# The first layer norm by halves of the tokens, the first weight piece in two parts, and the weights' low parts and flag sums spread otherwise over the engines

**Trace summary.** The page is one execution under the profiler, slowest core; times in us unless marked ns, Lnnn a source line. Parts: engine busy times, 40 slices in busy tenths (PEclk is TensorE's granted clock), DMA queues, the critical chain, the costliest instruction groups (busy, mean ns, idle before and its releaser), DMA issues.

```text
span 176.7 us, 4177 instructions; the slowest of 8 cores (175.0 to 176.7 us)
## 1 busy us (share of the span) xinstructions
PE 165.1 (93%) x1642; PEld 140.2 (79%) x1642; DVE 123.7 (70%) x259; ACT 120.0 (68%) x238; POOL 67.8 (38%) x68
## 2 busy tenths in 40 slices
PE   6889999999999989999899999999999999979991
PEld 6878778888778767878688889988998888968991
DVE  0899999999566959846959776746488586348222
ACT  3168769697957599577998366359962169677870
POOL 2446699999557405034300000003330145354330
PEclk9999999999999999999999999999999999999999
DMA  5899920000000000000354403402300000000101
GB/s 110 219 306 306 354 93 0 0 2 0 4 0 0 0 0 0 4 0 4 84 128 105 107 7 88 99 0 49 79 0 4 0 6 0 0 0 0 33 2 33
DMA packets 7204, 9.83 MB, mean 56 GB/s; under 512 B 912, under 2 KB 4624, under 8 KB 7184
## 3 DMA queue, kind: packets, MB, share of 16 engines
q1 hardware_dynamic: 7184, 9.55, 19.9%
HBM read 6.11 MB, written 0.26 MB: 36 GB/s over the span
## 4 chain that ended last, share of the span: by engine, by line
PE 67%; DVE 13%; ACT 9%; issue 4%; DMA 2%; POOL 2%; ACTq 0%
PE banks L651 20%; PE banks L604 11%; PE banks L618 8%; PE banks L739 6%; PE banks L597 6%; PE banks L782 4%; PE banks L800 4%; PE banks L821 3%; DMA x_tok<-in_x_prefix 2%; PE banks L706 2%; PE banks L592 1%; DVE nh L1205 1%; PE banks L675 1%; POOL ee L1522 1%; ACT ee L1008 1%
## 5 line engine op out<-in xcount | busy, mean ns | idle before, releaser
L1515 POOL TENSOR_TENSOR alB<-fullAB,ahB 128x512 fp32r<-128x512 f32 x12 | 18.5, 1556 | 6.2 <-ACT ahB L995 4.5
L1515 POOL TENSOR_TENSOR alA<-fullAB,ahA 128x512 fp32r<-128x512 f32 x10 | 17.9, 1809 | 3.5 <-DVE ahA L1272 2.1
L1008 ACT ACTIVATE ee<-banks 128x512 f32<-128x512 f32 x24 | 14.6, 610 | 6.8 <-PE banks L604 4.7
L994 ACT ACTIVATE fullAB<-banks,sc 128x512 f32<-128x512 f32 x16 | 11.1, 691 | 6.4 <-PE banks L651 6.4
L1317 DVE SCALAR_TENSOR_TENSOR kt<-ee,rr 128x512 f32<-128x512 f32 x16 | 10.7, 688 | 5.2 <-ACT rr L1010 5.2
L604 PE MATMUL banks<-wah,nh 128*128 128x512 f32 x32 | 13.2, 414 | 0.5 <-DVE nl L1207 0.3
L739 PEld LDWEIGHTS banks<-vt,kt 64*64 64x64 f32 (+1 forms) x352 | 11.6, 135 | 2.5 <-issue 1.8
L739 PE MATMUL banks<-vt,kt 64*64 64x65 f32 (+1 forms) x352 | 12.9, 221 | 0.3 <-ACT vs L1035 0.3
L1515 POOL TENSOR_TENSOR alL<-fullLR,ahL 128x256 fp32r<-128x256 f32 x12 | 8.8, 731 | 11.5 <-ACT ahL L995 9.0
L1503 POOL TENSOR_TENSOR root_fL<-spread_fL,power 128x2 f32<-128x2 f32 x1 | 0.7, 725 | 32.4 <-DVE spread_fL L1183 32.4
L651 PE MATMUL banks<-ahB,wh 128*128 128x512 f32 x32 | 12.9, 403 | 0.2 <-POOL alB L1515 0.2
(11 more groups left out here) (215 smaller groups left out, 503.2 us busy)
## 6 DMA issues: line engine op xcount, KB each, us to landing
vs<-vt SPq DMA_DIRECT2D x16, 130.0 KB, 2.4
w_raw<-in_ternary SPq DMA_DIRECT2D x4, 512.0 KB, 9.2
a_raw<-in_attn SPq DMA_DIRECT2D x4, 512.0 KB, 13.9
w_raw<-in_ternary SPq DMA_DIRECT2D x3, 256.0 KB, 6.3
qo<-qf SPq DMA_DIRECT2D x3, 256.0 KB, 3.2
f_raw<-in_plain SPq DMA_DIRECT2D x1, 512.0 KB, 15.8
x_tok<-in_x_prefix SPq DMA_DIRECT2D x1, 256.0 KB, 4.1
x_tok<-in_x_own SPq DMA_DIRECT2D x1, 256.0 KB, 4.5
```

The source lines that it names most:

```text
L994: nc.scalar.activation(kept_full(job), src, ACT.Gelu, **scale).then_inc(*step("gelu_full", job))
L1008: nc.scalar.activation(ee[k % NE][:, :], bank(job), ACT.Exp).then_inc(*step("exp", job))
L1515: nc.gpsimd.tensor_tensor(al[U][dst(kind)][:, m, :], kept_full(job), ah[U][dst(kind)][:, m, :].bitcast(F32), ALU.subtract).then_inc(*step( ...
```

**Starting point.**

| what | value |
|---|---|
| median of 3 runs | 178.41 us |
| the profiled execution | 178.52 us, span 176.7 us (slowest of 8 cores; others from 175.0) |
| TensorE matmul busy | 165.1 us (93%) |
| VectorE busy | 123.7 us (70%) |
| ScalarE busy | 120.0 us (68%) |
| GpSimd busy | 67.8 us (38%) |
| chain that ended last | PE 67%, DVE 13%, ACT 9%, issue 4%, DMA 2%, POOL 2% |

**Reference program.**

```python
def ffn(x):                        # weights are -1, 0 or 1, each output column has a scale s
    h = silu(x @ w1.T * w1_s) * (x @ w2.T * w2_s)      # 128 -> 512, twice
    h = gelu(h @ h1.T * h1_s)                          # 512 -> 512
    h = gelu(h @ h2.T * h2_s)                          # 512 -> 512
    return h @ w3.T * w3_s                             # 512 -> 128
x = x + 0.5 * ffn(layernorm(x))                        # the change acts here
z = layernorm(x)
a = z + linear_attention(layernorm(z, ln1_g, ln1_b))   # causal, phi = elu + 1, 16 heads of 64
b = a + gelu(layernorm(a, ln2_g, ln2_b) @ Wf1) @ Wf2
x = x + b
x = x + 0.5 * ffn(layernorm(x))
```

**Patch.**

- x_prefix is loaded in two transfers of 256 tokens, and x_own only after the first weight piece. The host lays x out by partitions (1 KB or 2 KB in a row for each partition, 512 bytes before), and the output likewise.
- The first weight piece (512 columns, two tiles) is cut into two pieces of 256 columns; there are eight pieces now, renumbered.
- Norm A runs in two halves on every engine, each with a bank, a root and a semaphore of its own; tile 0 of A's first layer is multiplied in halves of 256 columns (`first_in_halves`).
- The statistics of unit B move behind norm A on VectorE; norm B stands behind tile 2 of A instead of tile 1, and its transposes use bank 6.
- The high part of old piece 1 (new piece 2) stays on ScalarE, its low part moves from GpSimd to VectorE.
- VectorE summed two pieces of 1024 columns (the second half of H1 and the second half of H2) and ScalarE the other two; now VectorE sums only the second half of H2, and ScalarE three pieces of 1024 columns.
- VectorE's list between norm A and the branch is in another order; the scales half1, half12 and s3 come behind unit B's gates.
- The throwaway transposes before norm A go from 38 and 8 to 22, 3 and 3.

```diff
-    PIECES = [(0, FH), (FH, H1), (H1, H1 + 2 * FH), (H1 + 2 * FH, H2), (H2, H2 + 2 * FH), (H2 + 2 * FH, W3), (W3, WCOLS)]
+    PIECES = [(0, FH // 2), (FH // 2, FH), (FH, H1), (H1, H1 + 2 * FH), (H1 + 2 * FH, H2), (H2, H2 + 2 * FH), (H2 + 2 * FH, W3), (W3, WCOLS)]
     NPC = len(PIECES)
...
-        place_norm("A", 6)
-        place_first("A", (0, 1))
-        place_norm("B", 7)
-        place_first("A", (2, 3))
-        place_first("B")
+        for h in range(2):
+            place(("T", "A", h), 6 + h, "lo_A", h)
+        place_first("A", (0, 1, 2))
+        place_norm("B", 6)
+        place_first("A", (3,))
+        place_first("B", (0, 1, 2))
         place("flag", 7, "flag", "flag")
+        place_first("B", (3,))
         place_hidden("H1", "A")
...
-        HI_BY_ACT = (1,)
+        HI_BY_ACT = (2,)
         signal("w_hi_act", HI_BY_ACT)
         signal("w_hi", [k for k in range(NPC) if k not in HI_BY_ACT])
-        LO_BY_POOL = (1,)
-        signal("w_lo_pool", LO_BY_POOL)
-        signal("w_lo", [k for k in range(NPC) if k not in LO_BY_POOL])
-        SUM_BY_DVE = (3, 5)
+        signal("w_lo", range(NPC))
+        SUM_BY_DVE = (6,)
         signal("sum_dve", SUM_BY_DVE)
...
         def _(sp):
-            for u, name in enumerate(("x_prefix", "x_own")):
-                sp.dma_start(x_tok[u][:, :, :], t[name].rearrange("(q p) d -> p q d", p=P)).then_inc(in_x[u], 16)
+            for h in range(2):
+                own = slice(2 * h, 2 * h + 2)
+                sp.dma_start(x_tok[0][:, own, :], t["x_prefix"].rearrange("p (q d) -> p q d", d=D)[:, own, :]).then_inc(in_first[h], 16)
             for k, (a, b) in enumerate(PIECES):
                 sp.dma_start(w_raw[:, a:b], t["ternary"][:, a:b]).then_inc(in_w[k], 16)
                 if k == 0:
+                    sp.dma_start(x_tok[1][:, :, :], t["x_own"].rearrange("p (q d) -> p q d", d=D)).then_inc(in_own, 16)
+                if k == 1:
                     sp.dma_start(sc[:, :], t["vectors"]).then_inc(in_v, 16)
...
                 sp.wait_ge(*done("added", ("W3", U)))
-                sp.dma_start(out.rearrange("(q p) d -> p q d", p=P)[:, half_tokens(U), :], x_tok[1][:, half_tokens(U), :])\
+                sp.dma_start(out.rearrange("p (q d) -> p q d", d=D)[:, half_tokens(U), :], x_tok[1][:, half_tokens(U), :])\
                     .then_inc(out_done, 16)
...
                 transposes(("T", i), [tokens[:, q, :] for q in range(WIDTH[i[-1]] // P)])
+            def first_norm(h):
+                pe.wait_ge(*done("xn_A", h))
+                transposes(("T", "A", h), [xn[0][:, q, :] for q in (2 * h, 2 * h + 1)])
+            def first_in_halves():
+                hi, lo = norm_parts("A")
+                to = {x: use((x, "A", 0)) for x in "gv"}
+                for h in range(2):
+                    own = slice(h * HALF, (h + 1) * HALF)
+                    pe.wait_ge(*done("lo_A", h))
+                    for x, w in (("g", W1), ("v", W2)):
+                        cols = slice(w, w + P)
+                        ins = two_or_three(to[x][:, own], 3, [(cols, hi[:, own], lo[:, own], None)])
+                        if h:
+                            ins.then_inc(*finished((x, "A", 0)))
...
                     if terms == 3:
-                        pe.wait_ge(*done("w_lo_pool" if k in LO_BY_POOL else "w_lo", k))
+                        pe.wait_ge(*done("w_lo", k))
             def first(U, terms, ms=range(KT)):
                 i = U if U in "AB" else "t" + U
                 hi, lo = norm_parts(i)
-                pe.wait_ge(*done(f"lo_{i}", "lo"))
+                pe.wait_ge(*done(f"lo_{i}", 1 if U == "A" else "lo"))
                 for m in ms:
...
             def program(terms):
-                weights_ready((2, 3), terms)
+                weights_ready((3, 4), terms)
                 hidden_layer("H1", "A", terms)
                 hidden_layer("H1", "B", terms, (0, 1))
-                weights_ready((4, 5), terms)
+                weights_ready((5, 6), terms)
                 hidden_layer("H2", "A", terms)
                 hidden_layer("H1", "B", terms, (2,))
-                weights_ready((6,), terms)
+                weights_ready((7,), terms)
                 last("A", terms)
...
             pe.wait_ge(*done("ident", "ident"))
-            unread(38, ("T", "A"))
-            norm("A")
-            unread(8, ("g", "A", 0))
+            unread(22, ("T", "A", 0))
+            first_norm(0)
+            unread(3, ("g", "A", 0))
+            first_norm(1)
+            unread(3, ("g", "A", 0))
             weights_ready((0,), 3)
-            first("A", 3, (0, 1))
+            first_in_halves()
+            weights_ready((1,), 3)
+            first("A", 3, (1,))
+            weights_ready((2,), 3)
+            first("A", 3, (2,))
             norm("B")
-            weights_ready((1,), 3)
-            first("A", 3, (2, 3))
+            first("A", 3, (3,))
             first("B", 3, (0, 1, 2))
...
+            def first_high(h):
+                act.wait_ge(*done("pe_norm", ("T", "A", h)))
+                nc.scalar.copy(nh[0][:, h * HALF:(h + 1) * HALF], bank(("T", "A", h), HALF)).then_inc(*step("hi_A", h))
             def gated_high(U, m):
...
             low_sum(0)
-            norm_high("A")
-            act.wait_ge(in_w[1], 16)
-            a, b = PIECES[1]
-            nc.scalar.copy(wh[:, a:b], w_raw[:, a:b]).then_inc(*step("w_hi_act", 1))
+            first_high(0)
             low_sum(1)
+            first_high(1)
+            act.wait_ge(in_w[2], 16)
+            a, b = PIECES[2]
+            nc.scalar.copy(wh[:, a:b], w_raw[:, a:b]).then_inc(*step("w_hi_act", 2))
+            low_sum(2)
             act.wait_ge(in_v, 16)
-            first("A", (lambda: low_sum(2), lambda: norm_high("B"), lambda: gated_high("A", 1), lambda: low_sum(4)))
-            first("B", (lambda: (gated_high("A", 3), low_sum(6)), lambda: None, lambda: (flag_value(), gated_high("B", 1))))
+            first("A", (lambda: low_sum(3), lambda: norm_high("B"), lambda: (gated_high("A", 1), low_sum(4)), lambda: low_sum(5)))
+            first("B", (lambda: (gated_high("A", 3), low_sum(7)), lambda: None, lambda: (flag_value(), gated_high("B", 1))))
             gated_high("B", 3)
...
+            def first_stats(h):
+                tiles = (2 * h, 2 * h + 1)
+                for q in tiles:
+                    ins = nc.vector.bn_stats(bst["A"][:, q, :], x_tok[0][:, q, :])
+                ins.then_inc(*step("stats_A", ("parts", h)))
+                dve.wait_ge(*done("stats_A", ("parts", h)))
+                for q in tiles:
+                    ins = nc.vector.bn_aggr(bag["A"][:, q, :], bst["A"][:, q, :])
+                ins.then_inc(*step("stats_A", ("stats", h)))
+                dve.wait_ge(*done("stats_A", ("stats", h)))
+                nc.vector.tensor_scalar(spread["A"][:, 0, 2 * h:2 * h + 2], bag["A"][:, 2 * h:2 * h + 2, 1], *SPREAD["once"], ALU.mult, ALU.add)\
+                    .then_inc(*step("spread_A", h))
+            def first_normalise(h):
+                dve.wait_ge(*done("root_A", h))
+                for q in (2 * h, 2 * h + 1):
+                    ins = nc.vector.scalar_tensor_tensor(xn[0][:, q, :], x_tok[0][:, q, :], bag["A"][:, q, 0:1],
+                                                         root["A"][:, 0, q:q + 1].to_broadcast([P, D]), ALU.subtract, ALU.mult)
+                ins.then_inc(*step("xn_A", h))
+            def first_low(h):
+                own = slice(h * HALF, (h + 1) * HALF)
+                dve.wait_ge(*done("hi_A", h))
+                nc.vector.tensor_tensor(nl[0][:, own], bank(("T", "A", h), HALF), nh[0][:, own].bitcast(F32), ALU.subtract).then_inc(*step("lo_A", h))
             def normalise(i):
...
-            def gated(U, ms=range(KT), between=()):
+            def gated_high(U, m):
+                job = ("v", U, m)
+                dve.wait_ge(*done("gated", job))
+                nc.vector.tensor_copy(ah[U][0][:, m, :], kept_full(job)).then_inc(*step("gated_hi_dve", job))
+            def gated(U, ms=range(KT), high_part=True):
                 for m in ms:
...
                                                    ALU.mult, ALU.mult).then_inc(*step("gated", job))
-                    if gated_hi_by(job) == "gated_hi_dve":
-                        dve.wait_ge(*done("gated", job))
-                        nc.vector.tensor_copy(ah[U][0][:, m, :], kept_full(job)).then_inc(*step("gated_hi_dve", job))
-                    if m < len(between):
-                        between[m]()
+                    if high_part and gated_hi_by(job) == "gated_hi_dve":
+                        gated_high(U, m)
...
             nc.vector.memset(power[:, :], -0.5).then_inc(*step("power", "power"))
-            for u, i in enumerate("AB"):
-                dve.wait_ge(in_x[u], 16)
-                stats(i)
-            normalise("A")
+            for h in range(2):
+                dve.wait_ge(in_first[h], 16)
+                first_stats(h)
```

(64 more changed lines are left out.)

**Outcome.** The edit hardly moved the run time (-0.41%).

The change takes 177.73 us (median of 6 runs, 177.16 to 177.78), the kernel before 178.43 us (6 runs, 177.98 to 178.72). The ratio is 0.9959, with an interval from 0.9946 to 0.9972: faster by 0.70 us, where 1.6 us were forecast and the range ended at 178.1 us. The direction was right, the size less than half.

The account below looks back on a forecast made before the run. TensorE was taken to set the end almost throughout, so the gain is what moves its first matmul and the branch. 178.41 - 2.3 (lead) + 0.7 (given back) = 176.8 us, 8 times in 10 between 175.9 and 178.1.

Parts of the forecast that it names:

- The start: Up to tile 0 of A: first half's matmuls at about 8 us, tile 0 ending near 10.2, a lead of 2.3 us.
- How much is given back: Between first matmul and branch: 0.7 us of the lead lost, through norm B's later place and ScalarE's added sum.
- ScalarE as the strongest counter-case: Before the flag: ScalarE's last sum ends later, flag at 22.3 instead of 21.78 us, time 178.9 us; slower: 0.07.
- Behind the branch: After the branch: TensorE's list shifts with it, high parts ready in time; the output's longer rows may add a tenth.

**Why the prediction was right in direction and wrong in size.**

**The main cause.** The change brought the first matmul forward by 2.4 us, and the branch by 0.56 us in the mean of the cores and 0.70 us on the slowest one; the kernel gained 0.70 us. (The branch is where the program for two or three terms begins; TensorE reads the flag, the sum of the weights' low bits, just ahead of it.) The lead was lost because what TensorE needs a few microseconds later was not brought forward with it: first of all the third weight piece (512 columns, for tiles 2 and 3). It landed at 9.48 us in the mean of the cores, not sooner than before (8.95). VectorE starts its low part 1.35 us behind the start of its copy (ScalarE's copy and ScalarE's sum of the piece come first), and from there its list runs almost without a gap (0.36 us idle of 7.42) to the gate of tile 3 (the instruction that forms the gated product of unit A's last tile), and the flag comes 2.38 us behind the start of that gate: 9.80 us in all. This stretch stayed at 9.79 to 9.85 us with two of ScalarE's sums cut to 64 columns, with unit B's statistics left out, and with both. Within one execution, with the statistics left out, the piece came 1.61 us later on one core than on another, and so did the flag, with first matmuls 0.32 us apart.

What an earlier start alone is worth shows with tile 0 multiplied whole again: the first matmul was 0.9 us later, and from the start of the third piece's copy to the flag it took 11.46 us, against 11.14 with the change and 11.25 with ScalarE's two sums cut. So 0.9 us of the lead was worth 0.2 to 0.3 us; the kernel's ratio was 0.9973 (0.9937 to 1.0009), which can't be told from the change's 0.9959.

**The start: right.** I put the first half's matmuls at about 8 us, the second half's at 9, and the end of tile 0 near 10.2. They began at 7.86 and 9.18 us on the slowest core, and tile 1 followed at 9.98. In the mean of the cores the two halves of x landed 2.5 and 2.7 us after their issues, and the whole 3.5 us before (4.1 on the slowest core). (The Trainium skill, "DMA: Bandwidth & Descriptors", in its section on the anatomy of one DMA on the SWDGE (gpsimd) path, that is one issued by GpSimd, fits such a transfer by a fixed 2.0 us plus its bytes at 436 GB/s. By that an estimate would be 2.6 us for 256 KB and 2.3 for 128 KB. These loads, which SyncE issues with others right behind them, took longer, and the two sizes lie 0.8 to 1.0 us apart instead of 0.3; no run here shows the fixed part by itself.)

**How much is given back: the step that failed.** I allowed 0.7 us, for norm B and for ScalarE's added sum. It was 1.9 us. The flag, which I had put at 19.7 to 20.3 us, came at 20.64 us in the mean and 21.08 on the slowest core, and the branch at 22.96 us there instead of 22.0. Read off TensorE's gaps: 0.29 us for the second half of norm A, 0.31 at tile 2 (the first that needs the third piece), 0.09 and 0.17 for norm B, 0.38 more in front of the flag, and 0.6 in smaller pauses. Norm B, for which I had allowed some tenths, cost about that. I had left out the third weight piece, which is behind the gap at tile 2 and, through VectorE's list, behind the gate and the sums that the flag waits for. I took it that the same bytes arrive in the same order and so nothing behind would wait. But the same order gives no earlier time: ScalarE began to copy that piece at 9.50 us in the mean of the cores both before and after, only that before, the piece had landed at 8.95 and the copy began when it was ScalarE's turn, and afterwards it was the piece's landing (9.48). TensorE needed its low part at 14.29 us before and would have had use for it at 11.5 after. On the slowest core the stall was 0.85 us (0.69 of it idle time in the trace). With unit B's statistics left out, which freed 1.4 us of VectorE, VectorE merely waited up to 2.5 us for this piece, and from the start of its low part to the flag it took 9.84 us as with the change (9.80).

**But that piece alone isn't the cause either.** With x_own, the tokens of unit B, loaded behind it and unit B's statistics left out, the stall at tile 2 was gone on every core, and the flag came only 0.3 us sooner than with the statistics alone left out (176.59 us, ratio 0.9905); VectorE's gate of tile 3 was the next wait. There the piece's copy had begun 0.8 us sooner (8.04 instead of 8.87 us). Several chains ended within a few tenths of one another, so none gives back the 1.9 us by itself.

**ScalarE as the strongest counter-case: it did not happen.** I feared that ScalarE's three long sums would bring the flag to 22.3 us and the time to 178.9. With two of them cut to 64 columns ScalarE stood idle 2.1 us before its last pieces and the wait in front of the flag stayed at 0.61 us. The profile puts this wait down to ScalarE's last sum, which is the last to end; but both that sum and VectorE's start behind VectorE's gate of tile 3. With both last sums, of VectorE and of ScalarE, cut to 64 columns, the flag came 0.63 to 0.67 us behind the start of the last matmul instead of 1.01. VectorE is the full engine from the third piece's low part on: with one sum of 1.2 us given back to it, the flag came 1.0 us later and the kernel took 179.40 us (ratio 1.011); that is more than the 1.0 us, since on four cores the longer wait was also followed by a stretch at half TensorE's clock (granted 0.50 for 2.8 us), which cost 1.0 us more there.

**Behind the branch: right.** I said that all that follows shifts with it. From the branch to the end of the span it was 152.8 us before and 152.9 after, so the tenth that the output's longer rows might have brought was not there.

**What stays open.** How much of the change's gain is the earlier x and how much the order of the lists; a kernel with x_prefix in one transfer was not tried. The third piece's arrival differs by 0.6 us between executions, as much as the single effects, and each kernel has one profiled execution, so differences of the flag below half a microsecond are safe only where the stretch behind the low part shows them. The copy of the piece began at 9.50 us in the change's profiled execution, and at 8.83 to 9.03 in those of the six other kernels with the same loads. The three of them whose stretch from the low part to the flag stayed at 9.79 to 9.85 us took 0.9930 to 0.9940 of the kernel before, against the change's 0.9959. So a part of the shortfall, some 0.3 to 0.5 us by these ratios, may be a late piece in the change's own measurement; this is not shown, and it would still leave the gain below the 1.6 us forecast.

**What to carry to other kernels.**

When a start is brought forward, look up for every later input of the engine that leads when it is there, not only when it was used: a transfer whose landing was hidden behind a busy list shows no wait in the trace before, and becomes the wait as soon as the list is shorter. If the list behind it has no idle time, its lateness is passed on in full: here 1.61 us of a later piece were 1.61 us of a later flag. Take as the gain the smallest of these leads up to the next point where everything meets, here the flag. And where a wait is put down to one engine, ask which earlier step both it and its neighbours hang on; cutting the named work alone may change nothing.

**What the runs showed of the hardware.**

- VectorE's normalisation of unit B (four tiles of 128x128) took 2.17 us before, with GpSimd busy on the third piece's low part (1.38 us) beside it, and 1.13 us after (1.14 on two cores), when GpSimd had nothing to do, each on all eight cores. Moving a low part off GpSimd so gave VectorE back 1.0 us, more than the 0.69 us that the low part costs on VectorE. (The Trainium skill, "GPSIMD Engine Reference", in its specifications, says that GpSimd shares its SBUF interfaces with VectorE and contends with VectorE instructions that have two SBUF inputs. The normalisation has two, x and the roots; the two durations agree with it.) One core before, then one after:

```profile
10.83 2.17 DVE L1189 SCALAR_TENSOR_TENSOR xn<-x_tok,bag_B,root_B 128x128 f32<-128x128 f32 x4
...
11.47 1.38 POOL L1540 TENSOR_TENSOR wl<-w_raw,wh 128x512 fp32r<-128x512 f32 x1 [2.24 <-ACT ahB L1066]
```

```profile
12.70 1.13 DVE L1227 SCALAR_TENSOR_TENSOR xn<-x_tok,bag_B,root_B 128x128 f32<-128x128 f32 x4
```

- A single wait of TensorE can cost more than its length: with one more sum on VectorE, the gap of 1.45 us on core 3 was followed by 2.8 us at a granted clock of 0.50, and the branch came 1.0 us later than the wait alone explains. The length of the gap alone did not decide it: the clock fell on four cores with gaps of 1.11, 1.15, 1.28 and 1.45 us, and stayed at 1.00 on four with 1.11, 1.11, 1.12 and 1.20 us. With the change the longest idle time of TensorE in this stretch was 0.69 us, and no core's mean clock was below 0.993 in the profiled execution.
- The flag's matmul started 0.35 to 0.40 us after the end of ScalarE's last accumulate on every core of every kernel here. Behind the end of VectorE's last reduction it started 0.50 to 0.54 us later in the kernels before and after, but 0.63 to 0.69 us on five cores with tile 0 multiplied whole, so the flag was released by ScalarE's sum, and the constant time behind VectorE's only says that both start behind the same gate.
- The same load on the same queue lands at times up to 0.9 us apart from core to core: the first half of x was taken up between 2.83 and 3.72 us in one execution.
